# One sequence ahead behind the first norm, and step-size work moved within the state loop of a fused decoder layer

**Trace summary.** The page is one execution under the profiler, slowest core; times in us unless marked ns, Lnnn a source line. Parts: engine busy times, 40 slices in busy tenths (PEclk is TensorE's granted clock), DMA queues, the critical chain, the costliest instruction groups (busy, mean ns, idle before and its releaser), DMA issues. The chain is left out here.

```text
span 1164.8 us, 18986 instructions
## 1 busy us (share of the span) xinstructions
PE 981.0 (84%) x5175; PEld 543.5 (47%) x5176; DVE 848.9 (73%) x1705; ACT 720.7 (62%) x2005; POOL 543.5 (47%) x372
## 2 busy tenths in 40 slices
PE   6799889989889898988898778877838999999920
PEld 2345544544454444445444434533424666666610
DVE  1598799789679868977997897798743444444466
ACT  3768868957786776678677666854913444444420
POOL 2565364357536725662673566367051332233323
PEclk9899999999999989999999999999968999999975
DMA  4000000000100100010000000001231111111143
GB/s 112 9 1 28 2 1 19 10 2 0 46 2 1 37 10 1 0 45 2 1 21 17 1 1 28 2 1 73 92 124 41 41 41 44 43 41 41 41 122 112
DMA packets 39399, 36.54 MB, mean 31 GB/s; under 512 B 6560, under 2 KB 35360, under 8 KB 38944
## 3 DMA queue, kind: packets, MB, share of 16 engines
q1 hardware_dynamic: 33792, 25.99, 7.7%
q0 software_dynamic: 4352, 8.99, 2.1%
q10 hardware_dynamic: 1184, 0.70, 0.3%
HBM read 23.99 MB, written 11.67 MB: 31 GB/s over the span
## 5 line engine op out<-in xcount | busy, mean ns | idle before, releaser
L409 POOL TENSOR_TENSOR scan<-du,w 128x1024 f32<-128x1024 f32 x128 | 300.5, 2356 | 254.6 <-ACT w L556 150.6
L817 DVE TENSOR_TENSOR_SCAN scan<-bank,scan 128x512 f32<-128x512 f32 x240 | 282.7, 1206 | 2.9 <-ACT bank L568 2.7
L1304 PE MATMUL y_ps<-w,ident 128*128 128x512 f32 x480 | 225.8, 592 | 0.0
L568 ACT ACTIVATE bank<-delta,a_neg 128x512 f32<-128x512 f32 x240 | 165.7, 691 | 92.0 <-DVE scan L817 90.1
L474 POOL DMA_INDIRECT y<-aoT,dest x72 | 69.6, 966 | 172.0 <-DVE aoT L1147 167.7
L823 DVE TENSOR_TENSOR w<-scan,bank 128x1024 f32<-128x1024 f32 x120 | 143.4, 1195 | 3.1 <-issue 2.2
L1304 PEld LDWEIGHTS y_ps<-w,ident 128*128 128x128 f32 x480 | 91.1, 190 | 75.5 <-issue 61.0
L1106 DVE TENSOR_TENSOR zpos<-zabs,bank 128x512 f32<-128x512 f32 x74 | 51.0, 689 | 79.6 <-PE bank L1577 78.5
L556 ACT ACTIVATE w<-bank 128x512 f32<-128x512 f32 x121 | 70.8, 585 | 40.5 <-PE bank L1285 40.1
L603 ACT ACTIVATE prob<-y_ps,nmax 128x128 f32<-128x128 f32 x256 | 91.5, 434 | 0.2 <-DVE nmax L885 0.2
L603 ACT ACTIVATE prob<-bank,nmax 128x128 f32<-128x128 f32 x256 | 90.0, 389 | 2.2 <-DVE nmax L885 2.2
(11 more groups left out here) (248 smaller groups left out, 1850.8 us busy)
## 6 DMA issues: line engine op xcount, KB each, us to landing
qk<-xg SPq DMA_DIRECT2D x79, 65.0 KB, 1.9
cn<-in_ctx SPq DMA_DIRECT2D x8, 256.0 KB, 2.9
mask_b<-in_mask SPq DMA_DIRECT2D x8, 256.0 KB, 3.0
w<-in_w1T SPq DMA_DIRECT2D x1, 2048.0 KB, 8.3
w<-in_w3T SPq DMA_DIRECT2D x1, 2048.0 KB, 7.7
prob<-in_w2T SPq DMA_DIRECT2D x1, 2048.0 KB
u<-y SPq DMA_DIRECT2D x4, 512.0 KB, 4.8
w<-in_x SPq DMA_DIRECT2D x6, 256.0 KB, 3.0
```

The source lines that it names most:

```text
L409: g_.tensor_tensor(bu[:, n % 3], du[:, :, :], b_row[:, n % 3, :].unsqueeze(1).broadcast_to((P, 2, T)), ALU.mult).then_inc(s["bu_sb"], 1)
L568: A(bank[(6 if n else 4) + h], delta[:, h, :], ACT.Exp, scale=a_neg[:, h, n:n + 1]).then_inc(s["a_ps"], 1)
L817: v_.tensor_tensor_scan(hst[:, n % 3, h, :], bank[(6 if n else 4) + h], bu[:, n % 3, h, :], 0.0, ALU.mult, ALU.add).then_inc(s["h_sb"], 1)
L1304: last = MM(y_ps[:, h], ident[:, :], hc[:, n % 3, h, :], start=False, stop=False, skip_group_check=True)
```

**Timings so far.**

| | before |
|---|---|
| median of three executions | 1170.87 us (1167.75 to 1172.53) |
| profiled execution, its span | 1166.58 us, 1164.8 us |
| TensorE (PE) busy | 981.0 us, 84% |
| VectorE (DVE) busy | 848.9 us, 73% |
| ScalarE (ACT) busy | 720.7 us, 62% |
| GpSimd (POOL) busy | 543.5 us, 47% |
| mean granted TensorE clock | 0.952 of full speed |

**Task.**

```python
# scan layer
xs, res = split(x @ W_in)
u = silu(causal_conv(xs) + conv_b)
x_dbl = u @ W_x                                   # 64 low-rank, 16 of B, 16 of C
delta = softplus(x_dbl[..., :64] @ W_dt + b_dt)   # the step size
h_n = scan(exp(delta * A_n), delta * B_n * u)     # for each state n of 16, along the tokens
y = (sum_n h_n * C_n + u * D) * silu(res)
x = layernorm(x + y @ W_out)                      # the first norm
# attention: Q from x, K and V from the context, rotary embedding on q and k
q, k, v = rope(x @ Wq.T), rope(ctx @ Wk.T), ctx @ Wv.T
x = layernorm(x + softmax(mask(q @ k.T / sqrt(8))) @ v @ Wo.T + bo)
# 2 of 8 experts per token
x = layernorm(x + sum_e wte_e * ((silu(x @ w1_e.T) * (x @ w3_e.T)) @ w2_e.T))
```

**Change tried.** Behind the first norm, the two batches are sequence 0 alone and sequences 1 to 3, where they were 0 to 1 and 2 to 3. The two step-size products go through one bank at states 8 and 10 (before: two banks, both at state 11), the low-rank product ahead of them at state 6 (before: 10), and ScalarE's parts follow; its exponentials come at states 12 and 13 and its logarithm in state 14. The gate's inputs come one state earlier. ScalarE makes all four masked copies of the keys ahead of the norm's scales. VectorE's product of state 14 goes ahead of the first scan of state 15 (before: between its two scans).

```diff
--- before.py
+++ after.py
@@ -267,7 +267,9 @@
             return (m - 1 if m else None), (m + 1 if m + 1 < G else None), (m + 2 if m + 2 < G else None)
 
         seqs = (slice(0, 2), slice(2, 4))
-        toks = (slice(0, 2 * L), slice(2 * L, 4 * L))
+
+        ahead = ((0, 1), (1, S))
+        ahead_toks = (slice(0, L), slice(L, T))
 
         @block.sync
         def _(sp):
@@ -590,7 +592,7 @@
 
             def x1_in(g, r):
                 at(act, "x1T_ps", 2 * g + r + 1)
-                A(x1T[:, toks[r]], bank[0][:, toks[r]], ACT.Copy).then_inc(s["x1T_sb"], 1)
+                A(x1T[:, ahead_toks[r]], bank[0][:, ahead_toks[r]], ACT.Copy).then_inc(s["x1T_sb"], 1)
 
             def exps(g, t, k):
                 if t >= 2:
@@ -670,10 +672,12 @@
                     if e is not None:
                         if n == 4:
                             bc_hi(e, 3)
-                        if n == 11:
+                        if n == 7:
                             dtl_out(e)
-                        if n == 12:
-                            step_parts(e, 0, 3)
+                        if n in (9, 11):
+                            step_parts(e, (n - 9) // 2, 1)
+                        if n == 14:
+                            step_log(e)
                     if c is not None:
                         if n == 5:
                             x_in(c, 3)
@@ -681,9 +685,9 @@
                             conv_out(c, 0)
                         if n == 10:
                             conv_out(c, 1)
+                        if n == 12:
+                            res_out(c, 0)
                         if n == 13:
-                            res_out(c, 0)
-                        if n == 14:
                             res_out(c, 1)
                     if 1 <= n and n + 1 < NST:
                         decay(m, n + 1, 1)
@@ -692,24 +696,20 @@
                     if e is not None:
                         if n == 5:
                             bc_middle(e)
+                        if n == 12:
+                            step_exp(e, 0)
                         if n == 13:
-                            step_parts(e, 1, 1)
-                        if n == 14:
-                            step_exp(e, 0)
                             step_exp(e, 1)
-                            step_log(e)
                     if n + 3 < NST:
                         b_out(m, n + 3)
                 g = m
                 if c is not None:
                     silus(c)
-                own_k(g, 2)
+                for j in (2, 3, 0, 1):
+                    own_k(g, j)
                 ln_scale1(g, 0)
-                own_k(g, 3)
                 ln_scale1(g, 1)
-                own_k(g, 0)
                 x1_in(g, 0)
-                own_k(g, 1)
                 v_out(g)
                 x1_in(g, 1)
                 if e is not None:
@@ -872,12 +872,13 @@
             def rope_q(g, r):
                 for i in range(2):
                     at(dve, "q_ps", 4 * g + 2 * r + i + 1)
-                    TT(rotq[:, i, toks[r]].rearrange("p (s t) -> p s t", s=2), bank[4 + 2 * r + i][:, 0:2 * L].rearrange("p (s t) -> p s t", s=2),
-                       rope[:, i, :].unsqueeze(1).broadcast_to((P, 2, L)), ALU.mult).then_inc(s["rotq_sb"], 1)
+                    n = ahead[r][1] - ahead[r][0]
+                    TT(rotq[:, i, ahead_toks[r]].rearrange("p (s t) -> p s t", s=n), bank[4 + 2 * r + i][:, 0:n * L].rearrange("p (s t) -> p s t", s=n),
+                       rope[:, i, :].unsqueeze(1).broadcast_to((P, n, L)), ALU.mult).then_inc(s["rotq_sb"], 1)
 
             def add_q(g, r):
                 at(dve, "rotq_sb", 4 * g + 2 * r + 2)
-                TT(qk[:, 0, toks[r]], rotq[:, 0, toks[r]], rotq[:, 1, toks[r]], ALU.add).then_inc(s["q_sb"], 1)
+                TT(qk[:, 0, ahead_toks[r]], rotq[:, 0, ahead_toks[r]], rotq[:, 1, ahead_toks[r]], ALU.add).then_inc(s["q_sb"], 1)
 
             def maxima(g, t, k):
                 for c in (2 * k, 2 * k + 1):
@@ -985,6 +986,8 @@
                 w, e, c = parts(m)
                 g = m
                 for n in range(1, NST):
+                    if n == NST - 1:
+                        times_c(m, n - 1)
                     states(m, n, 0)
                     if n == 1 and m >= 2:
                         spots(m - 2)
@@ -993,7 +996,8 @@
                     if n == 1 and w is not None:
                         normed(w, S - 1)
                         second_stats(w, range(S - 1))
-                    times_c(m, n - 1)
+                    if n < NST - 1:
+                        times_c(m, n - 1)
                     states(m, n, 1)
                     if w is not None:
                         if n == 1:
@@ -1235,7 +1239,7 @@
 
             def res(c, h, b):
                 if c >= 2:
-                    at(pe, "z_sb", 2 * (c - 1) + 1)
+                    at(pe, "conv_sb", 2 * (c - 2) + 2)
                     at(pe, "res_sb", 2 * (c - 2) + h)
                 MM(bank[b].rearrange("p (s t) -> p s t", s=S), w_in[:, DIN + h * P:DIN + (h + 1) * P], xT[:, :, KCONV - 1:],
                    start=True, stop=True).then_inc(s["res_ps"], 1)
@@ -1260,16 +1264,12 @@
                     last = MM(bank[1], w_dtl[:, h].rearrange("p r n -> p (r n)"), u[:, m % 2, h, :], start=(h == 0), stop=(h == 1))
                 last.then_inc(s["dtl_ps"], 1)
 
-            def steps(m, bs):
+            def steps(m, h, b):
                 at(pe, "dtl_sb", m + 1)
                 if m:
-                    if m + 1 < G:
-                        at(pe, "conv_sb", 2 * (m - 1) + 2)
-                    else:
-                        at(pe, "bc_res1", m + 1)
-                for h in range(2):
-                    r = slice(DTR * h, DTR * h + DTR)
-                    MM(bank[bs[h]], w_dt[r, :], dtl[r, :], start=True, stop=True).then_inc(s["z_ps"], 1)
+                    at(pe, "z_sb", 2 * m + h)
+                r = slice(DTR * h, DTR * h + DTR)
+                MM(bank[b], w_dt[r, :], dtl[r, :], start=True, stop=True).then_inc(s["z_ps"], 1)
 
             def row_b(m, n):
                 at(pe, "b_sb", NST * m + n)
@@ -1352,19 +1352,19 @@
                     MM(bank[2][:, 0:P], ident[:, :], ident[:, :], start=True, stop=True)
 
             def x1_t(g, r):
-                at(pe, "x1_sb", S * g + 2 * r + 2)
+                at(pe, "x1_sb", S * g + ahead[r][1])
                 if r == 0:
                     at(pe, "b_sb", NST * g + NST)
                 else:
                     at(pe, "x1T_sb", 2 * g + 1)
-                for t in range(2 * r, 2 * r + 2):
+                for t in range(*ahead[r]):
                     last = TR(bank[0][:, t * L:(t + 1) * L], x1[:, t, :], ident[:, :])
                 last.then_inc(s["x1T_ps"], 1)
 
             def queries(g, r):
                 at(pe, "x1T_sb", 2 * g + r + 1)
                 for i in range(2):
-                    MM(bank[4 + 2 * r + i][:, 0:2 * L], (wqT, wqrT)[i][:, :], x1T[:, toks[r]], start=True, stop=True).then_inc(s["q_ps"], 1)
+                    MM(bank[4 + 2 * r + i][:, 0:(ahead[r][1] - ahead[r][0]) * L], (wqT, wqrT)[i][:, :], x1T[:, ahead_toks[r]], start=True, stop=True).then_inc(s["q_ps"], 1)
 
             def scores(g, t, k):
                 if t == 0:
@@ -1380,8 +1380,8 @@
                         at(pe, "p_sb", 16 * g + 4 * (t - 1) + c + 1)
                     o = bank[2 + c].rearrange("p (j m) -> p j m", j=4)
                     MM(o, identb[:, :], mbias[:, t, :].unsqueeze(1).broadcast_to((P, 4, L)), start=True, stop=False)
-                if k == 0 and t in (0, 2):
-                    at(pe, "q_sb", 2 * g + t // 2 + 1)
+                if k == 0 and t in (0, 1):
+                    at(pe, "q_sb", 2 * g + t + 1)
                     at(pe, "k_heads_sb", 4 * g + 4)
                 for c in (2 * k, 2 * k + 1):
                     o = bank[2 + c].rearrange("p (j m) -> p j m", j=4)
@@ -1469,7 +1469,8 @@
             low_steps(0)
             res(0, 1, 3)
             x_t(1, 6)
-            steps(0, (4, 5))
+            steps(0, 0, 4)
+            steps(0, 1, 5)
             conv(1, 0, (0, 1, 2, 3), 7)
             row_b(0, 0)
             conv(1, 1, (0, 1, 2, 3), 6)
@@ -1505,10 +1506,10 @@
                     if e is not None:
                         if n == 3:
                             bc(e, 3)
-                        if n == 10:
+                        if n == 6:
                             low_steps(e)
-                        if n == 11:
-                            steps(e, (3, 1))
+                        if n in (8, 10):
+                            steps(e, (n - 8) // 2, 1)
                     if c is not None:
                         if n == 4:
                             x_t(c, 3)
@@ -1516,8 +1517,8 @@
                             conv(c, 0, ((0, 1), (2, 3))[n - 5], 3)
                         if n in (7, 8, 9):
                             conv(c, 1, {7: (0,), 8: (1,), 9: (2, 3)}[n], 3)
```

(4 more changed lines are left out.)

**Forecast.** It took VectorE in the state loop, TensorE close behind, and a ScalarE-TensorE-VectorE chain behind the first norm as bounds. Terms of +6 to +8, +3 and -4 us summed to +5 to +7; it predicted 1175 us, range 1155 to 1184.

**Outcome.** Change in run time: +0.95%.

| | before | after |
|---|---|---|
| median of eleven executions each | 1168.24 us (1162.05 to 1176.75) | 1178.64 us (1177.38 to 1182.73) |
| ratio | | 1.0095, 95% interval 1.0069 to 1.0121 |
| profiled execution, its span | 1166.58 us, 1164.8 us | 1180.08 us, 1178.3 us |
| TensorE busy | 981.0 us | 985.6 us |
| VectorE busy | 848.9 us | 853.7 us |

Every ratio is of executions in the faster state; one of the kernel with the low-rank product alone, 1726.12 us at a mean clock of 0.555, is left out of its ratio. The work is the same; it stands elsewhere.

What follows compares the result with a forecast made beforehand.

Steps and rivals of the forecast that it cites:

- The low-rank product in state 6 delays VectorE by 1.0 us per group: State loop: 1.7 us more TensorE work in state 6 makes VectorE wait about 1.0 us for the broadcast of state 7.
- Nothing else in the loop costs, so the moves are worth 6 to 8 us: State loop: VectorE cannot give the state 6 wait back; six groups have both jobs, +6 to +8 us.
- The moved product of state 14 costs 0.4 us per group, 3 us: Last states: scan of state 15, residual and broadcast come about 1.1 us later; 0.4 us per group remains, +3 us.
- One sequence ahead gains 0.5 us per group: Behind the first norm: first scores some 1.0 us earlier, second sequence's later; 0.5 us per group counted, -4 us.
- ScalarE's earlier exponentials gain nothing: ScalarE: earlier exponentials free it only at a place where it waits for statistics, so nothing is gained.
- The way to the other side, the clock staying full behind the norm: Behind the norm: shorter idle keeps TensorE's clock full; 3 us on the path in each of eight groups, about 1150 us.

**Why the prediction came out as it did.**

The prediction was 1175 us, 4 us above the 1170.87 us then known for the kernel before, with a range of 1155 to 1184 us, though its own terms summed to 5 to 7 us more. The kernel took 1178.64 us against 1168.24 us in the larger comparison, 10.4 us more. The main cause is that the state loops got longer by 24.05 us in all (425.10 to 449.15 us over eight groups), because TensorE's work put into states 6, 8 and 10 and the moved product of state 14 hold back the products of VectorE, which the loop is bound by (busy for 52.92 of 53.26 us in the fourth group). With the step-size and gate moves put alone into the kernel before, the loops took 16.45 us more and the kernel became 0.72% slower. Some 1.7 us of the 24.05 are a clock of 0.97 in the seventh group's loop, by estimate: with more unused products in the kernel before, the same loop had 0.97 and took 54.89 us, and without them 1.00 and 53.20 us. Of the 24.05 us, 10.1 us came back behind the loops.

- **The low-rank product in state 6 delays VectorE by 1.0 us per group.** Right: the product of state 7 began 1.06 us later after the loop's start (27.53 against 26.47 us), and with this move alone the loop of the middle groups was 0.93 to 1.02 us longer. It was counted for six groups alike; in the first it cost 3.11 us, since TensorE there also waits 1.98 us for a key rotation that holds the bank.
- **Nothing else in the loop costs, so the moves are worth 6 to 8 us.** This step failed: it was 16.45 us. The prediction never priced the split of the step-size product. Its halves of 64 rows ran at the same time before, four records in 1.13 us, and alone each takes 1.12 us. At states 8 and 10 TensorE is late again, and VectorE waits 0.44 and 0.40 us ahead of the products of states 9 and 10. With the halves put apart at states 11 and 12 in the kernel before, the loops took 5.2 us more. All parts of the moves but the low-rank product cost 8.3 us; how much of it is the split alone was not measured.
- **The moved product of state 14 costs 0.4 us per group, 3 us.** Right in its mechanism, too small in size: the loop is 0.7 us longer with it than without it (56.41 against 55.72 us), as TensorE's residual and last broadcast start behind a later scan, after 1.41 us of idle.
- **One sequence ahead gains 0.5 us per group.** Wrong in sign: alone, it made the stretch 0.28 us longer at full clock (16.68 against 16.40 us) and the kernel 0.8% slower, most of that by the clock, which was below full level in five groups and not four, at 0.78 or 0.79 in four of them, where it had been in one. The first scores come 0.3 us sooner and not 1.0, and the transposes of the probabilities wait 0.58 us more for the longer second batch. Together with ScalarE's free time it gained 0.12 us.
- **ScalarE's earlier exponentials gain nothing.** Not tested alone. They make room for the key copies, which put first without them cost 1.34 us in each of the first two groups. With the step-size moves alone and with the whole change the sum behind the loops is the same, 143.60 and 143.57 us, each with one group off the full clock (0.92 and 0.77).
- **The way to the other side, the clock staying full behind the norm.** It happened in three of the four groups that had lost it, and yet the kernel didn't get faster. It was priced at 3 us in each of eight groups, from the one group that had the clock at 0.78; three others had 0.92 and four had 1.00. The 1150 us that it gave also lay outside the stated range. From the first queries to the first transposes of the probabilities, where it acts, only 3.1 us came back in all, as the sixth group fell deeper (0.77, from 0.92).
- **What the prediction lacked altogether:** a loop that ends later can find GpSimd further on. From the third to the seventh group, the copy of the transposed x1 starts 1.7 us after the last of GpSimd's eight scatters, in both kernels (2.0 and 2.3 us in the eighth). The scatters end 1.2 us sooner against the loop's end after the change (4.3 against 5.5 us after the output product began), so the first queries start 1.3 us sooner in the four middle groups, and 7.0 us came back in all. How far GpSimd is ahead doesn't follow the loop's length alone: with the low-rank product moved alone those loops were 1.0 us longer and the scatters ended 1.0 us sooner, with all step-size moves 2.5 us longer and 0.5 us sooner. The first two groups, which have no scatters, gained 0.2 us each there, so some 5.3 us are the scatters' part, by estimate. That the scatters matter is shown by moving them alone, ahead of the two mask operations, in the kernel before: 1.2% faster, with the first queries 6.0 us earlier in all, and 7.4 us more where the clock no longer fell. The prediction took the norm's chain for the limit there.

So the total was near by luck: the loop was priced at 9 to 11 us and cost 24, and 10 us came back where 4 had been forecast, from another cause. What remains open is which groups lose the clock. With the product of state 14 put back the loops were 5.7 us shorter and the kernel no faster (1183.46 us), as two groups fell instead of one. Nor is it the same in every execution: the kernel before took 1159.77 us at a mean clock of 0.960 and 1177.17 us at 0.939. At a mean clock of 0.957 it took 1161 to 1163 us and the changed kernel 1178 to 1179 us, so at the same mean clock they lie some 16 us apart, and not 10. No run here says beforehand which groups will fall.

**What to carry to other kernels.**

Price extra work on a second engine by its slack in that very state, and price a half of a paired product as the whole once its partner is gone (1.12 against 1.13 us here). Before an expected gain or loss is summed over a chain, look for a third engine whose work runs past the same point: here GpSimd's scatters, behind no wait that names them, gave back some 5 of the loop's 24 us, and moving them alone made the kernel 1.2% faster, where the whole change made it 1.0% slower. One part put alone can show the opposite sign of what it does in company, so take the loop and the stretch behind it apart in the trace, and compare totals only beside the mean clock of the executions.

**What the runs showed of the hardware that was not expected.**

- Two products of 64 rows on the two halves of the array, issued one behind the other, took 1.13 us together (four records), and each by itself 1.12 us (two records). The Trainium skill, "TensorEngine Tiling (Array Packing)", Key Properties, says that different tiles can run in parallel; the trace agrees.
- Where GpSimd issues scatters (0.96 us each, one every 1.26 us), a wait of ScalarE for TensorE ended 1.7 us after the last issue had ended, although the transposes that it waits for had begun 1.64 us before it and have 0.44 us on record. With the scatters 3.4 us earlier against the loop it ended 0.7 to 1.4 us earlier, and VectorE's first wait for the output product then ended 1.4 to 2.0 us later than in groups without scatters (2.90 to 3.60 against 1.54 us after it began, third to sixth group). Why is not shown.
- The same instructions do not always get the same clock. In the changed kernel the fifth and the sixth group do the same work behind the loop; in both the first transposes begin 5.5 us after the output product and the first queries 0.8 us later; one has 1.00 throughout and takes 18.08 us, the other 0.77 and takes 22.46 us. The Trainium skill, "TensorE: Matmul & The Clock Gate", Part 1 (What's actually happening), says that the window of activity runs freely against the kernel. That would fit; no run here shows it.
- With the idle time behind the norm filled by unused products, the clock stayed full there in all groups, and it fell in the loops of the third to seventh group, where it had been full before (0.97 and 1.7 us each). Single loops fell so in other kernels too, in the changed kernel the seventh.
